# Graph layers with a recurrent tail: the output of the first half of the nodes on ScalarE and GpSimd, and other orders of the engines' work

**Profiler page.** The page is one execution under the profiler, slowest core; times in us unless marked ns, Lnnn a source line. Parts: engine busy times, 40 slices in busy tenths (PEclk is TensorE's granted clock), DMA queues, the critical chain, the costliest instruction groups (busy, mean ns, idle before and its releaser), DMA issues.

```text
span 171.0 us, 2323 instructions; the slowest of 8 cores (169.3 to 171.0 us)
## 1 busy us (share of the span) xinstructions
PE 160.3 (94%) x736; PEld 105.3 (62%) x736; DVE 103.4 (60%) x285; ACT 76.8 (45%) x146; POOL 61.4 (36%) x88
## 2 busy tenths in 40 slices
PE   6998879999899999999999999999999999999962
PEld 6954448878544664454656845685478548664960
DVE  2740355899996878918883762466155635833594
ACT  3350546898560514111324651574256316531860
POOL 1430042625361022933534374046306612560330
PEclk9999999999999999999999999999999999999999
DMA  5998799991000060000000000000000000000003
GB/s 143 221 297 168 209 384 263 178 384 48 0 4 0 0 245 2 2 0 0 4 0 0 0 0 4 0 0 0 0 0 0 4 0 0 4 0 0 4 0 123
DMA packets 5056, 11.50 MB, mean 67 GB/s; under 512 B 562, under 2 KB 1074, under 8 KB 5044
## 3 DMA queue, kind: packets, MB, share of 16 engines
q1 hardware_dynamic: 5040, 11.35, 22.9%
q10 hardware_dynamic: 4, 0.00, 0.0%
HBM read 10.83 MB, written 0.52 MB: 66 GB/s over the span
## 4 chain that ended last, share of the span: by engine, by line
PE 70%; SPq 8%; DMA 6%; DVE 4%; ACT 4%; POOL 3%; issue 2%; POOLq 0%; DVEq 0%; ACTq 0%
PE bank L586 20%; PE bank L461 16%; SPq L377 7%; PE bank L416 7%; PE bank L412 6%; PE bank L413 6%; DMA adj_raw<-in_adjT 6%; PE bank L420 5%; POOL h_lo L1158 2%; DVE h L1045 1%; PE bank L509 1%; PE bank L566 1%; PE bank L505 1%; PE bank L506 1%; ACT gru_work L814 1%
## 5 line engine op out<-in xcount | busy, mean ns | idle before, releaser
L1141 POOL TENSOR_TENSOR gru_work<-gru_work,h 128x512 f32<-128x512 f32 (+1 forms) x11 | 13.1, 1197 | 33.9 <-ACT gru_work L801 33.9
L1107 POOL TENSOR_TENSOR rstd<-vareps,neghalf 128x2 f32<-128x2 f32 x20 | 14.1, 716 | 30.0 <-DVE vareps L902 20.1
L461 PE MATMUL bank<-adj_raw,cb 128*128 128x512 f32 x48 | 22.1, 599 | 2.5 <-DMA adj_raw<-in_adjT 2.5
L586 PE MATMUL bank<-edges,gn_hi 128*128 128x512 fp8e4 x80 | 20.6, 380 | 0.2
L586 PE MATMUL bank<-edges,gn_lo 128*128 128x512 fp8e4 x80 | 20.5, 379 | 0.0
L1011 DVE SCALAR_TENSOR_TENSOR s_lo<-bank,s_hi 128x512 fp32r<-128x512 f32 x10 | 6.9, 692 | 17.7 <-ACT s_hi L780 17.7
L461 PEld LDWEIGHTS bank<-adj_raw,cb 128*128 128x128 f32 x48 | 8.6, 190 | 13.2 <-issue 12.6
L461 PE MATMUL bank<-adj_raw,h 128*128 128x512 f32 x32 | 14.6, 592 | 0.0
L412 PE MATMUL bank<-h_hi,w_hi 128*128 128x512 f32 (+1 forms) x35 | 14.5, 414 | 0.0
L780 ACT ACTIVATE s_hi<-bank 128x512 fp32r<-128x512 f32 x10 | 6.0, 598 | 17.9 <-PE bank L586 17.9
L586 PEld LDWEIGHTS bank<-edges,gn_lo 128*128 128x128 f16 x80 | 7.8, 98 | 9.4
(11 more groups left out here) (123 smaller groups left out, 336.6 us busy)
## 6 DMA issues: line engine op xcount, KB each, us to landing
adj_raw<-in_adjT SPq DMA_DIRECT2D x16, 256.0 KB, 9.3
rows<-in_adj SPq DMA_DIRECT2D x8, 512.0 KB, 8.4
gru_work<-in_weights SPq DMA_DIRECT2D x1, 704.0 KB, 8.0
gru_work<-in_weights SPq DMA_DIRECT2D x2, 256.0 KB, 9.7
x_and_cols<-in_x SPq DMA_DIRECT2D x1, 266.0 KB, 3.2
x_and_cols<-in_x SPq DMA_DIRECT2D x1, 256.0 KB, 3.8
rms_b<-in_lines SPq DMA_DIRECT2D x1, 256.0 KB, 13.6
out<-x_and_cols SPq DMA_DIRECT2D x1, 256.0 KB, 2.1
```

Source lines behind the costliest of these rows:

```text
L461: last = pe.matmul(GATHER[c][:, :], (cb, inner, cb)[layer][:, m, :], adj_raw[:, c, m, :], start=(m == 0), stop=(m == KT - 1))
L586: last = pe.matmul(P_S[c][:, :], piece[:, m, :], edges[:, m, half(c)], start=(a == 0 and m == 0 and piece is gn_hi), stop=(a == 1 and m == ...
L1107: pool.tensor_tensor(rstd[j][:, ts], vareps[j][:, ts], neghalf[:, ts], ALU.pow).then_inc(rstd_done[j], 1)
L1141: pool.tensor_tensor(z_t[:, c, within(q)], z_t[:, c, within(q)], h[:, ending(c, q)], ALU.mult).then_inc(old_part_done, 1)
```

**Starting point.**

| | before |
|---|---|
| time, median of 3 runs | 173.18 us (172.73 to 175.38) |
| the profiled execution's own time | 172.82 us |
| its span on the slowest core | 171.0 us (cores: 169.3 to 171.0) |
| TensorE, matmul | 160.3 us busy, 94% of the span |
| VectorE | 103.4 us, 60% |
| ScalarE | 76.8 us, 45% |
| GpSimd | 61.4 us, 36% |
| chain that ended last, by engine | PE 70%, SyncE's queue 8%, DMA 6%, VectorE 4%, ScalarE 4%, GpSimd 3% |

**Task.**

```python
A = (adj != 0)
h = relu(layernorm(x))
for l in range(5):
    m = h @ weight[l]
    agg = A.T @ m
    gi, gh = agg @ w_ih.T + b_ih, h @ w_hh.T + b_hh
    r = sigmoid(gi_r + gh_r)
    z = sigmoid(gi_z + gh_z)
    n = tanh(gi_n + r * gh_n)
    h = (1 - z) * n + z * h
x = x + h * mask[:, None]
```

**Change tried.** For the first half, ScalarE multiplies the transposed state by the mask into a scratch tile (`masked`), GpSimd adds all of it to `x` in one operation, and `store 0` waits for that; VectorE's step `hT 4 0` is gone. The quarters of the second half stay on VectorE. The lists of all five engines are also in other orders. The code, and the ends and other touched parts of the lists:

```diff
@@ SP_ORDER
-    "x 0, x 1, cols 0 0, cols 0 1, cols 0 2, cols 0 3, cols 0 4, cols 0 5, cols 0 6, cols 0 7",
-    "cols 1 0, weights 0, cols 1 1, broadcast 0, cols 1 2, cols 1 3, cols 1 4, cols 1 5, cols 1 6",
-    "cols 1 7, weights 1, rows 0, rows 1, rows 2, broadcast 1, rows 3, rows 4, rows 5, weights 2",
-    "weights 3, rows 6, rows 7, store 0, store 1 0, store 1 1",
+    "x 0, x 1, cols 0 0, cols 0 1, cols 0 2, cols 0 3, cols 0 4, cols 0 5, weights 0, cols 0 6",
+    "cols 0 7, cols 1 0, cols 1 1, broadcast 0, cols 1 2, cols 1 3, cols 1 4, cols 1 5, cols 1 6",
+    "cols 1 7, weights 1, weights 2, rows 0, rows 1, weights 3, rows 2, rows 3, broadcast 1, rows 4",
+    "rows 5, rows 6, rows 7, store 0, store 1 0, store 1 1",
@@ PE_ORDER
-    "gather 0 1 0, mlp1 0, mlp1 1, mlp1 2, gather 0 1 1, gather 0 1 2, hidT 0, hidT 1, diag 1",
+    "gather 0 1 0, mlp1 0, mlp1 1, gather 0 1 1, mlp1 2, b1 3, gather 0 1 2, hidT 0, hidT 1, diag 1",
...
-    "zh 1 1, z 1 1, hn 1 1, hT 1 0, in 1 1, rh 2 0, hn 2 0, agg 2 0 0, hT 1 1, agg 2 0 1, agg 2 1 0",
+    "in 1 1, agg 2 0 0, agg 2 0 1, rh 2 0, hT 1 1, hn 2 0, zh 2 0, agg 2 1 0, agg 2 1 1, r 2 0, z 2 0",
...
-    "agg 4 0 0, agg 4 1 0, agg 4 1 1, r 4 0, z 4 0, in 4 0, rh 4 1 0, r 4 1 0, hn 4 1 0, hn 4 1 1",
-    "in 4 1 0, rh 4 1 1, r 4 1 1, zh 4 1 0, z 4 1 0, zh 4 1 1, z 4 1 1, in 4 1 1, hT 4 0, hT 4 1 0",
-    "hT 4 1 1",
+    "agg 4 1 1, r 4 0, z 4 0, in 4 0, rh 4 1 0, r 4 1 0, hn 4 1 0, in 4 1 0, rh 4 1 1, r 4 1 1",
+    "zh 4 1 0, z 4 1 0, zh 4 1 1, hn 4 1 1, z 4 1 1, in 4 1 1, hT 4 0, hT 4 1 0, hT 4 1 1",
@@ ACT_ORDER
-    "n 4 1 0, 1-z 4 1 0, z 4 1 0, z 4 1 1, 1-z 4 1 1, n 4 1 1",
+    "n 4 0, r 4 1 1, n 4 1 0, z 4 1 0, 1-z 4 1 0, z 4 1 1, 1-z 4 1 1, n 4 1 1, mask",
@@ DVE_ORDER
-    "rhn 4 1 0, narg 4 1 0, zn 4 0, h 4 0, rhn 4 1 1, zn 4 1 0, narg 4 1 1, hT 4 0, h 4 1 0, zn 4 1 1",
-    "h 4 1 1, hT 4 1 0, hT 4 1 1",
+    "narg 4 1 0, zn 4 0, h 4 0, rhn 4 1 1, narg 4 1 1, zn 4 1 0, zn 4 1 1, h 4 1 0, h 4 1 1, hT 4 1 0",
+    "hT 4 1 1",
@@ POOL_ORDER
-    "zh 1 0, split 2 0, zh 1 1, split 2 1, zh 2 0, split 3 0, zh 2 1, split 3 1, zh 3 0, split 4 0",
-    "zh 3 1, split 4 1, zh 4 0, zh 4 1 0, zh 4 1 1",
+    "zh 1 0, zh 1 1, split 2 0, split 2 1, zh 2 0, split 3 0, zh 2 1, split 3 1, zh 3 0, split 4 0",
+    "zh 3 1, split 4 1, zh 4 0, zh 4 1 0, zh 4 1 1, out",
@@
+        masked = ca[:, 0:TC, :]
...
+        masked_done = sem("masked_done")
+        first_out_done = sem("first_out_done")
...
             def store(c, q=None):
-                sp.wait_ge(out_done, count(c, q))
+                if q is None:
+                    sp.wait_ge(first_out_done, 1)
+                else:
+                    sp.wait_ge(out_done, q + 1)
                 nodes = ending(c, q)
                 ts = slice(nodes.start // P, nodes.stop // P)
                 sp.dma_start(out[:, ts, :], xb[:, ts, :]).then_inc(out_stored, 16)
...
+            def mask_turned():
+                act.wait_ge(h_turned, 2 * L - 1)
+                act.wait_ge(gn_lo_done, NC)
+                for t in range(TC):
+                    last = act.activation(masked[:, t, :], P_T[0][:, t * P:(t + 1) * P], ACT.Copy,
+                                          scale=col(MASK + t))
+                last.then_inc(masked_done, 1)
...
+            def add_masked():
+                pool.wait_ge(masked_done, 1)
+                pool.tensor_tensor(xb[:, tiles(0), :], xb[:, tiles(0), :], masked, ALU.add
+                                   ).then_inc(first_out_done, 1)
```

More of the change, by code:

```diff
@@ L842, in _ @@
                 "h0n": h0_nodes_hi, "h0T": h0, "agg": arrived_hi, "r": sig_r, "z": sig_z,
-                "1-z": one_minus_z, "n": tanh_n, "hT": nodes_hi, "bias": bias_rounded,
+                "1-z": one_minus_z, "n": tanh_n, "hT": nodes_hi, "mask": mask_turned, "bias": bias_rounded,
                 "weights": weights_hi, "fold": folded_hi})
@@ L1161, in _ @@
             run(POOL_ORDER, {"ident": identity, "power": norm_power, "msq": mean_square, "rms": rms_power, "weights": weights_lo,
-                             "bl2": add_b_l2, "zh": old_part, "split": split_state})
+                             "bl2": add_b_l2, "zh": old_part, "out": add_masked, "split": split_state})
 def kernel(**inputs):
```

**Forecast.** The prediction took a serial chain at the end as the bound: last tanh, new state, transpose, masked sum, store. The end 0.9 us longer (0.5 with overlapping masks), other orders cancelling or winning 0.2 us, gave 173.7 us, range 172.2 to 175.0.

**After the run.** Change in run time: +1.5%.

The changed kernel took 175.47 us (median of 4 runs, 175.08 to 176.47) beside 173.23 us for the kernel before (4 runs, 172.73 to 175.38). The ratio is 1.0149, 95% interval 1.0116 to 1.0182: 1.5% slower, about 2.6 us. The profiled execution took 175.08 us.

A forecast was written before the change was run, and what follows sets the result against it.

The forecast's parts named there:

- The end, forecast 0.9 us longer (0.5 us if the masks overlap): Kernel's end: the first half's longer path through masks, GpSimd sum and stores lengthens the span by 0.9 us, overlapping masks 0.5.
- The four masks: At the end, on ScalarE after its last tanh at 166.0 us: four 128x128 operations at 0.39 us, 1.6 us.
- the GpSimd sum: At the end, after the masks: one 128x512 GpSimd tensor operation of 1.29 us, so the sum is ready at 168.9 us.
- the three issues: At the end, SyncE issues three stores in order at 0.34 us each, ending near 170.0 us.
- the stores landed: At the end, 1.9 us of landing after the last store's issue gives a span of about 171.9 us.
- 0.4 us were credited: At the end, of 1.11 us of sums taken off VectorE, about 0.4 counted: it ends near 168.35, not 168.76 us.
- both quarters wait behind: At the end, SyncE issues in order with store 0 first, so both quarters' stores wait for the first half's sum, 168.9 us.
- I take these to cancel, or to win 0.2 us: TensorE's other new orders: a product's possible loss and shorter waits in the recurrent layer cancel or win 0.2 us.
- the first piece: On TensorE, a middle-layer product now behind a gather that waits 1.06 us for its transfer: up to the product's time lost.
- The later steps wait less for the split state: In the recurrent layer, later steps wait less for the split state, set against the product's loss; no separate size given.
- The rival, new orders that save TensorE 1 us or more, to 172.3 us: Ahead of the end, new orders remove 1 us or more of TensorE's waits: 172.3 us; no chance of its own given.

**Why the prediction had the direction and missed the size.**

The forecast was 173.7 us, 172.2 to 175.0 us, little changed and rather slower; 175.47 us is outside. It counted one cost, the new end, and let the other new orders cancel. Measured, the end is a third of the loss, and two reorderings of the work are most of the rest.

- **The end, forecast 0.9 us longer (0.5 us if the masks overlap): the path was right, the size came out partly by luck.** From the last start of the recurrent gather to the end of the span it went from 13.0 to 13.85 us, and with the new end alone in the kernel before the time rose by 0.44%, 0.76 us. The path is the forecast one: last tanh, masks, sum, three stores in order. But its terms missed in opposite directions. The four masks, forecast at 1.6 us, did overlap and took 1.12 us; with the GpSimd sum (forecast 1.29 us, measured 1.27 us) the first half was ready 3.54 us after its transposes began, where the forecast comes to 4.19 us. Behind it the three issues took 1.32 us and not 1.0 us, and the stores landed 2.1 to 2.8 us after their issue and not 1.9 us. VectorE did end 0.3 us earlier, where 0.4 us were credited. GpSimd isn't the cheap place for such a sum: its 1.27 us stand against 0.69 us for a 128x512 sum on VectorE in the kernel before. That fits the Trainium skill, GPSIMD Engine Reference, section 3.1, which has a two-operand fp32 sum on GpSimd at about twice VectorE's time. Here it is 1.8 times.
- **Within the end, "both quarters wait behind" the first half's store: true, but not where the cost lies.** In the changed kernel the first half's store left 0.03 us after its sum, and the quarters' stores behind it. With the quarters' stores put first the last issue came about 0.5 us earlier, but the time stayed 0.44% over before, because the 256 KB then landed last, up to 2.7 us after their issue. What is left as the cost is that the first half's sum is ready only behind the last tanh, the masks and the addition, 0.2 us before VectorE ends (169.84 and 170.03 us on the slowest core), so that its store no longer leaves 2.3 us ahead of the last one.
- **"I take these to cancel, or to win 0.2 us", of the other orders: this step failed.** Forecast at nothing or a gain of 0.2 us, they cost 1.4 us in the trace, in two pieces of 0.7 us. The forecast had seen the first piece: a middle-layer product put behind a gather that waits for its transfer "may" cost that product's time. It did. On a core where the gather started at 21.37 us in both kernels, to 0.01 us, the transposes behind came 0.92 us later, 0.7 us of it the product's three matmuls; with the product alone put back ahead of the gather they came 0.70 us earlier again and the time was 1.0094 of before and not 1.0149. Of the 1.35 us by which those transposes came later (median of the cores), 1.25 us were still there when the recurrent gather began: TensorE is busy 93% of the span, and the lost time wasn't made up.
- **"The later steps wait less for the split state", the other half of the same step: the wrong way round.** The split state is the new state in high and low parts, made by GpSimd. The new order asks for it earlier, in one step where the gather's 16 matmuls stood and in another where a product did, and GpSimd isn't ready: two waits, 0.7 us in all. From first to last start the recurrent gather took 75.3 us on every core, 74.6 us before, and 74.6 us again when only that layer's orders were put back. The sum should have counted, at each moved step, who makes its input and what runs meanwhile.
- **The rival, new orders that save TensorE 1 us or more, to 172.3 us: nothing of it came.** The waits got longer: 1.25 us and not 0.49 us in front of the MLP's gather (medians of the cores), 0.7 us and not none in the recurrent layer.

So the main cause of the 1.5% is not one thing: a ready product behind a waiting gather (0.7 us traced; 0.55% when put back), a state split that is no longer covered (0.7 us traced), and the later store of the first half (0.76 us). Together 2.2 us of the 2.6; with all three undone and every other part of the change kept, the time was 1.0004 of before (0.9967 to 1.0041). By the middle one of the eight cores' spans, taken over the runs, the product gave back 0.8 us (172.6 to 171.8 us) and the recurrent orders 1.0 us (to 171.6 us), and the new end alone cost 0.85 us (170.3 to 171.15 us): near the traced sizes. How the remaining 0.4 us divides isn't settled: each ratio is known to about 0.3%, and in the time of the slowest core the recurrent orders alone gave back 1.6 us, where the trace shows 0.7 us.

**What to carry to other kernels.**

On the engine that is busy all the time, a list of work in fixed order is a list of places to hide waits: before a step is moved, find the wait it was filling and whether the new place has one. When a step goes to idle engines, count its whole chain (here tanh, masks, sum, store) and not the time that it frees on the old one: 1.11 us of VectorE's work went, and the kernel got 0.76 us longer. Page totals don't show such a loss; the same instruction's start in two traces, core by core, does.

**What the runs showed of the hardware.**

A wait can cost more than its length. Core 7 of the changed kernel waited longest for the transfer of the MLP's gather (L467), behind which the product (L487, L488) now stands; this is the view of its stretches (the granted clock is the third number from the end) and then its timeline of TensorE.

```profile
15.00:20.00 5.00, 4.04 (x12) 1.80 (x10) 0.69 (x1) 1.97 (x5) 0.74 (x2) 1.00 0.62 154
20.00:25.00 5.00, 4.05 (x8) 2.27 (x9) 2.82 (x6) 0.63 (x1) 0.74 (x2) 0.69 1.02 369
25.00:30.00 5.00, 5.00 (x33) 4.18 (x32) 2.04 (x3) 3.45 (x8) 1.29 (x3) 0.97 1.01 320
```

```profile
20.95 2.85 PE L467 MATMUL bank<-adj_raw,cb 128*128 128x512 f32 x4 [1.92 <-DMA adj_raw<-in_adjT]
22.82 1.42 PE L487 MATMUL bank<-w_hi,ag_hi 128*128 128x512 f32 x1
24.03 0.63 PE L488 MATMUL bank<-w_lo,ag_hi 128*128 128x512 f32 x1
...
25.30 0.92 PE L449 MATMUL bank<-adj_raw,cb 128*128 128x384 f32 x3
```

After 1.92 us without work the granted clock fell to a mean of 0.69 over the stretch, so part of it ran at 1.2 in place of 2.4 GHz. From the product's start to the next gather core 7 needed 25.30 - 22.82 = 2.48 us, core 0 at full clock 24.09 - 22.76 = 1.33 us. Core 7's first transposes came 5.65 us behind the gather's start, against 4.02 us on the other seven cores. The length of one wait doesn't settle it: core 0 had waited 1.29 us and kept its clock, and core 5 kept it too, though it had waited 2.13 us for an earlier transfer. Up to 165 us no core of the profile before lost it, and in the changed kernel's profile only core 7 did, so this isn't what makes the median core slower; but the slowest core sets the time. The Trainium skill, TensorE: Matmul & The Clock Gate, Part 1, has the array's clock gated to half when TensorE has been idle. Core 7 shows such a fall, and core 5 that a wait of that length need not bring it.

A small store lands later right behind a large one. The 128 KB of a quarter landed 1.8 to 2.1 us after their issue when the 256 KB of the first half had left well ahead, 2.3 us before the last of them (kernel before, the eight cores, median of the two quarters), 2.2 to 2.7 us in the changed kernel, where they left right behind the 256 KB, and 1.8 to 2.1 us again when they left ahead of them. The 256 KB took 2.1 to 2.7 us in all three.
